# Even part of the post convolution computed once for a row and its mirrored row

## The diff under test

The even product is made for four rows only (and for row 32 in chunk 0). The second half of a chunk now holds the mirrored rows 61-4i to 64-4i (chunk 0: rows 61 to 63 and row 32), in rising order. Before the post product is added into the same PSUM slot, VectorE adds the even product, rows and columns turned, from PSUM to the mirrored rows' residual in `xs`; column 0 takes an add of its own. So TensorE's post product of a half waits for VectorE (`even_out`), and VectorE's add for TensorE (`even_mm`). The edge product and its additions are gone. The units of a post chunk are reordered: both even products, the next inverse transform, both post products. The attention weights (W) are folded in before the last column transform, and the last reduce chunk comes ahead of the first even product and inverse transform.

```diff
-SLOT_FREE = ("G", "EDGE", "G2", "PE")
+SLOT_FREE = ("G", "G2", "E0", "E1")
...
 def inverse_row(t, a):
-    return t + 32 * a
+    if a == 0:
+        return t
+    return S // 2 if t == 3 else 61 - t // 4 * 4 + t % 4
...
+        if g == 6:
+            order.append(("W", 0))
     order += [("D2", 7)]
     reduce_next(6)
-    order += [("D3", 6), ("D3", 7), ("W", 0), ("EDGE", 0), ("PE", 0), ("D4", 0)]
+    order += [("D3", 6), ("D3", 7)]
     reduce_next(7)
-    for i in range(NG):
-        order.append(("P0", i))
+    order += [("E0", 0), ("D4", 0), ("E1", 0), ("P0", 0), ("P1", 0), ("D4", 1)]
+    for i in range(1, NG):
+        order += [("E0", i), ("E1", i)]
         if i + 1 < NG:
             order.append(("D4", i + 1))
-        order.append(("P1", i))
+        order += [("P0", i), ("P1", i)]
...
+        ROW_BLOCKS = (((0, 0, 4), (CH // 2, 61, 3), (CH // 2 + 3 * S, S // 2, 1)), ((0, 0, 4), (CH // 2, 61, 4)))
...
+            def halves(t, b, i, half, own):
+                pairs = []
+                for first, row, n in ROW_BLOCKS[min(i, 1)]:
+                    row = row + (4 if row < S // 2 else -4) * i
+                    pairs.append((pixels(t, b, S * row, S * n)[:, 2 * half:2 * half + 2],
+                                  own[:, 2 * half:2 * half + 2, first:first + S * n]))
+                return pairs
...
                         for t in range(CT):
                             w = (wah[:, t, part], wal[:, t, part])
-                            split_product(dst[:, 0:CH // 2], w, [v[:, t, 4 * S * i:4 * S * (i + 1)] for v in (eh, el)],
-                                          first=(t == 0), last=False)
-                            top = S * (S // 2 - 4 * i) + S
-                            split_product(dst[:, CH // 2:CH], w, [v[:, t, top:top - CH // 2:-1] for v in (eh, el)],
-                                          first=False, last=False)
+                            mm = split_product(dst[:, 0:CH // 2], w,
+                                               [v[:, t, 4 * S * i:4 * S * (i + 1)] for v in (eh, el)],
+                                               first=(t == 0), last=False)
+                            if i == 0:
+                                mm = split_product(dst[:, CH - S:CH], w,
+                                                   [v[:, t, S * S // 2:S * S // 2 + S] for v in (eh, el)],
+                                                   first=False, last=False)
+                    mm.then_inc(even_mm, 1)
...
                 def post_conv(i, half):
                     k = slot((f"P{half}", i), last)
                     wait_emptied(pe, ("D4", i), b, last)
+                    pe.wait_ge(even_out, 2 * i + half + 1 + 2 * NCH * b)
...
-                        for o in range(KT):
-                            for t in range(CT):
-                                for w in (wah, wal):
-                                    mm = nc.tensor.matmul(psmall[:, 128 + 32 * o:160 + 32 * o],
-                                                          w[:, t, P * o:P * (o + 1)].bitcast(F32), edge[:, t, :],
-                                                          start=(t == 0 and w is wah), stop=(t == 1 and w is wal))
-                        mm.then_inc(edge_mm, 1)
...
+                    if kind in ("E0", "E1"):
+                        half, n = int(kind[1]), 3 if i == 0 else 4
+                        dve.wait_ge(res_full[half][i % 2], res_count(i, b))
+                        dve.wait_ge(even_mm, 2 * i + half + 1 + 2 * NCH * b)
+                        for m in range(2):
+                            src = pslot[:, slot((f"P{half}", i), last), CH * m:CH * (m + 1)].rearrange("p (h w) -> p h w", w=S)
+                            dst = xs[:, i % 2, 2 * half + m, CH // 2:CH].rearrange("p (h w) -> p h w", w=S)
+                            top = 3 - n if n < 4 else None
+                            nc.vector.tensor_tensor(dst[:, 0:n, 1:S], src[:, 3:top:-1, S - 1:0:-1], dst[:, 0:n, 1:S], ALU.add)
+                            add = nc.vector.tensor_tensor(dst[:, 0:n, 0], src[:, 3:top:-1, 0], dst[:, 0:n, 0], ALU.add)
+                        add.then_inc(even_out, 1)
...
                     elif kind in ("P0", "P1"):
                         half = int(kind[1])
-                        dve.wait_ge(res_full[half][i % 2], 32 * (i // 2 + 1) + RES_PER * b)
-                        if i == 0 and half == 0:
-                            dve.wait_ge(edge_out, b + 1)
-                        tiles = slice(2 * half, 2 * half + 2)
-                        low = xs[:, i % 2, tiles, CH // 2:CH:S]
-                        nc.vector.tensor_tensor(low, low, z0[:, tiles, 4 * i:4 * i + 4], ALU.add).then_inc(edge_added, 1)
-                        dve.wait_ge(edge_added, 2 * i + half + 1 + 2 * NCH * b)
+                        dve.wait_ge(res_full[half][i % 2], res_count(i, b))
+                        dve.wait_ge(even_out, 2 * i + half + 1 + 2 * NCH * b)
                         wait(u)
```

More of the change, by code:

```diff
@@ L173, in build @@
         xr = sb("xr", [P, CT, S + 2, S])
-        EW = (S // 2 + 1) * S + 2
+        EW = (S // 2 + 1) * S
         eh = sb("eh", [P, CT, EW], F32R)
@@ L201, in build @@
         im = sb("im", [P, CH])
-        edge = sb("edge", [P, CT, S // 2])
-        z0 = sb("z0", [P, KT, S // 2])
         attn = sb("attn", [P, CT, P])
@@ L280, in build @@
         f_high = sem("f_high")
[L281 to L284, removed]
+        even_mm = sem("even_mm")
+        even_out = sem("even_out")
         small = sem("small")
@@ L289, in build, with pixels @@
         exp_ready = sem("exp_ready")
+        ROW_BLOCKS = (((0, 0, 4), (CH // 2, 61, 3), (CH // 2 + 3 * S, S // 2, 1)), ((0, 0, 4), (CH // 2, 61, 4)))
+        def pixels(t, b, start, n):
+            return t[b].rearrange("(t p) h w -> p t (h w)", p=P)[:, :, start:start + n]
         def position(u, b, last):
@@ L317, in build @@
         SMALL_STEPS = {}
-        SMALL_NAMES = ["tot", "tsq", "edge0", "edge1", "nmaxed", "rn", "rnt", "rdiag0", "rdiag", "gplus", "gate",
+        SMALL_NAMES = ["tot", "tsq", "nmaxed", "rn", "rnt", "rdiag0", "rdiag", "gplus", "gate",
                        "scores", "nmax", "rsum", "attn"]
-        SMALL_WEIGHTS = [1, 1, 1, 1, 1, 1, 1, 1, 1, 1, 1, 19, 1, 1, 8]
+        SMALL_WEIGHTS = [1, 1, 1, 1, 1, 1, 1, 1, 1, 19, 1, 1, 8]
         at = 0
@@ L333, in e_block, with stored_count, res_count @@
             q = blk % 3
-            return (blk // 3, 1024 * q, 1024) if q < 2 else (blk // 3, 2048, S + 2)
+            return (blk // 3, 1024 * q, 1024) if q < 2 else (blk // 3, 2048, S)
         XS_PER = 16 * (NCH // 2)
-        RES_PER = 32 * (NCH // 2)
+        def stored_count(i, b):
+            return 32 * (i // 2 + 1) + (1 - i % 2) * 16 + (32 * (NCH // 2) + (1 - i % 2) * 16) * b
+        def res_count(i, b):
+            return 32 * (i // 2 + 1) + (1 - i % 2) * 16 + (32 * (NCH // 2) + (1 - i % 2) * 16) * b
         WR_PER = (2 * 16 + 16) * NG // NST
@@ L348, in _ @@
                 sp.dma_start(dst, src).then_inc(consts_in, 16)
-            def pixels(t, b, start, n):
-                return t[b].rearrange("(t p) h w -> p t (h w)", p=P)[:, :, start:start + n]
             def load_x(b, k):
@@ L359, in wait_x_split @@
                 sp.wait_ge(x_low, 2 * (k + 1) + 2 * NCH * b)
[L362 to L370, removed]
+            def halves(t, b, i, half, own):
[5 more added lines that the diff above has]
+                return pairs
             def load_res(b, k, half):
-                for a in range(2):
-                    sp.dma_start(summed(k, half, a), rows(x, b, k, half, a)).then_inc(res_full[half][k % 2], 16)
+                pairs = halves(x, b, k, half, xs[:, k % 2])
+                for src, dst in pairs:
+                    sp.dma_start(dst, src).then_inc(res_full[half][k % 2], 16)
             def write_rows(g, b, last):
@@ L452, in batch @@
                         wait_emptied(sp, (f"P{half}", k), b, last)
-                        for a in range(2):
-                            sp.dma_start(rows(out, b, k, half, a),
-                                         summed(k, half, a)).then_inc(stored[half][k % 2], 16)
+                        for dst, src in halves(out, b, k, half, xs[:, k % 2]):
+                            sp.dma_start(dst, src).then_inc(stored[half][k % 2], 16)
                         n = 2 * k + half - 1
@@ L459, in batch @@
                             kb, hb = n // 2, n % 2
-                            sp.wait_ge(stored[hb][kb % 2], 32 * (kb // 2 + 1) + RES_PER * b)
+                            sp.wait_ge(stored[hb][kb % 2], stored_count(kb, b))
                             load_res(b, kb + 2, hb)
@@ L464, in batch @@
                     for half in range(2):
-                        sp.wait_ge(stored[half][k], RES_PER * (b + 1))
+                        sp.wait_ge(stored[half][k], stored_count(NCH - 2 + k, b))
                     if more:
@@ L675, in batch @@
                         mm.then_inc(filled, 1)
```

(18 more changed lines are left out.)

## The program it belongs to

```python
xr = relu(batchnorm(depthwise3x3(reduce_w @ x)))           # 256 channels
fft_feat = fft2(xr, norm='ortho')
qkv = fft_feat.reshape(B, 8, 32, 4096)
attn = softmax(temperature * real(qn @ qn^T))               # qn: normed rows of qkv
out = ifft2(attn @ qkv.real, norm='ortho').real
g = sigmoid(gate_w2 @ relu(gate_w1 @ mean(xr)))
fwm = ifft2(fft_feat * fft2(g * xr)).real
y = post_w @ concat(out, fwm) + post_b + x                  # 512 channels
```

## Baseline

| | |
|---|---|
| time, median of 3 runs | 3889.22 us (3880.37 to 3890.39) |
| profiled execution, its own time | 3888.37 us |
| its span | 3886.6 us |
| TensorE (PE) busy | 3552.9 us, 91% |
| VectorE (DVE) busy | 2597.8 us, 67% |
| ScalarE (ACT) busy | 1870.5 us, 48% |
| mean granted TensorE clock | 0.956 of full |
| chain that ended last | PE 68%, ACT 12%, issue 9%, DVE 7%, DMA 4% |

### Profiler output for the unedited kernel

How to read it: one execution, slowest core, us unless ns; L and a number is a source line. 1 busy time by engine, 2 the same in 40 slices (tenths; PEclk the granted TensorE clock), 3 DMA queues, 4 the chain that set the end, 5 groups by cost and what they waited for, 6 DMA issues and landing times.

```text
span 3886.6 us, 57073 instructions
## 1 busy us (share of the span) xinstructions
PE 3552.9 (91%) x20384; PEld 2727.1 (70%) x20384; DVE 2597.8 (67%) x3609; ACT 1870.5 (48%) x2771; POOL 1.3 (0%) x8
## 2 busy tenths in 40 slices
PE   4499999999999999999999999999999999999989
PEld 3368586685967759577685866859677595776848
DVE  5668575775857659575685757857576595766823
ACT  4553635446264453735536354462644537355340
POOL 0000000000000000000000000000000000000000
PEclk8799999999999999999999999999999999999989
DMA  4245655455565555655456554555556556464545
GB/s 131 82 157 187 204 162 189 154 189 196 168 196 162 186 172 168 201 166 182 157 192 195 162 185 162 189 188 172 189 165 189 178 173 197 158 190 158 189 158 173
DMA packets 522013, 677.44 MB, mean 174 GB/s; under 512 B 29536, under 2 KB 422912, under 8 KB 521728
## 3 DMA queue, kind: packets, MB, share of 16 engines
q1 hardware_dynamic: 521728, 673.45, 53.7%
HBM read 404.90 MB, written 268.44 MB: 173 GB/s over the span
## 4 chain that ended last, share of the span: by engine, by line
PE 68%; ACT 12%; issue 9%; DVE 7%; DMA 4%; SPq 0%; ACTq 0%; DVEq 0%
PE pslot L495 53%; PE pslot L698 6%; DVE xr L941 3%; PE pslot L559 3%; PE psmall L683 2%; ACT staged L829 2%; PE pslot L577 2%; ACT pix L809 2%; DMA cols<-rows_to_columns 2%; DMA rows_to_columns<-staged 2%; ACT half_sq L832 1%; ACT padded L729 1%; ACT eh L813 1%; DVE Z L1055 1%; ACT staged L877 1%
## 5 line engine op out<-in xcount | busy, mean ns | idle before, releaser
L941 DVE SCALAR_TENSOR_TENSOR xr<-padded,dw_sb,xr 128x1024 f32<-128x1024 f32 x1024 | 1248.5, 1277 | 0.5
L495 PE MATMUL pslot<-eh,wah 128*128 128x256 f32 x2048 | 603.9, 295 | 0.0
L889 ACT ACTIVATE fxh<-pslot,gate 128x512 fp32r<-128x512 f32 x256 | 161.6, 682 | 916.0 <-PE pslot L698 778.2
L495 PE MATMUL pslot<-el,wah 128*128 128x256 f32 x2048 | 593.1, 290 | 0.0
L495 PE MATMUL pslot<-eh,wal 128*128 128x256 f32 x2048 | 591.9, 289 | 0.0
L928 DVE TENSOR_TENSOR fxl<-xs,fxh 128x1024 fp32r<-128x1024 f32 x256 | 307.8, 1222 | 325.6 <-ACT fxh L724 323.7
L1125 DVE SCALAR_TENSOR_TENSOR xs<-pslot,po_b,xs 128x512 f32<-128x512 f32 x512 | 360.8, 746 | 235.6 <-PE pslot L495 224.5
L495 PE MATMUL pslot<-fxh,wrh 128*128 128x512 f32 x1024 | 422.1, 412 | 42.2 <-DVE fxl L928 22.7
L724 ACT ACTIVATE fxh<-xs 128x1024 fp32r<-128x1024 f32 x256 | 269.3, 1059 | 327.7 <-PE pslot L495 325.7
L495 PE MATMUL pslot<-fxh,pwh 128*128 128x512 f32 x1024 | 408.5, 399 | 2.9 <-DVE fxl L1106 2.8
L495 PE MATMUL pslot<-fxl,wrh 128*128 128x512 f32 x1024 | 408.9, 399 | 0.0
(11 more groups left out here) (111 smaller groups left out, 4853.9 us busy)
## 6 DMA issues: line engine op xcount, KB each, us to landing
xs<-in_x SPq DMA_DIRECT2D x128, 1024.0 KB, 5.7
xs<-in_x SPq DMA_DIRECT2D x512, 256.0 KB, 3.1
out_y<-xs SPq DMA_DIRECT2D x512, 256.0 KB, 2.3
rows_to_columns<-staged SPq DMA_DIRECT2D x256, 256.0 KB, 3.6
cols<-rows_to_columns SPq DMA_DIRECT2D x128, 512.0 KB, 4.3
columns_to_rows<-staged SPq DMA_DIRECT2D x128, 512.0 KB, 3.2
pix<-columns_to_rows SPq DMA_DIRECT2D x128, 512.0 KB, 4.6
staged<-in_reduce_wt SPq DMA_DIRECT2D x1, 512.0 KB, 3.2
```

What stands on the lines that cost most here:

```text
L495: mm = nc.tensor.matmul(dst, w[a], v[c], start=first and n == 0, stop=last and n == 2, skip_group_check=True)
L889: a = nc.scalar.activation(fxh[:, CT * (i % 2) + t, :], pslot[:, k, CH * t:CH * (t + 1)], ACT.Copy, scale=gate[:, t:t + 1])
L941: nc.vector.scalar_tensor_tensor(out=conv_out(t, j), in0=conv_view(t, j, tap), scalar=dw_sb[:, t, tap:tap + 1], in1=conv_out(t, j), op0=AL ...
```

## Expected

TensorE set the pace before; afterwards VectorE's 13.15 us plus waiting makes 13.8 us a chunk with taps. About +5 us in each of 15 images, the last saving 25: 3889 + 75 - 25 = 3940 us, range 3865 to 4005.

## Timing with the edit

Run time went up by 4.0%.

| | before | after |
|---|---|---|
| time, median | 3887.53 us (4 runs) | 4040.65 us (4038.82 to 4043.86, 4 runs) |
| ratio after / before, 95% interval | | 1.0398 (1.0380 to 1.0416) |
| span of the profiled execution | 3886.6 us | 4037.0 us |
| TensorE busy | 3552.9 us | 3290.4 us |
| VectorE busy | 2597.8 us | 2757.3 us |

A forecast was written before the change was run, and what follows sets the result against it.

The forecast's parts named there:

- TensorE's saving: Post stage: dropping 24 even products takes 2.8 us off TensorE's 13.15 us, leaving about 10.3 us for a chunk.
- The last image: The one image without taps: it saves about 25 us.
- the middle chunks: Post-stage chunks with taps: 13.8 us each, from VectorE's 13.15 us plus waiting for the post product.
- the eight turned adds: VectorE, each post chunk: about 0.4 us for 252 elements, column add 0.1 us more; 2.0 us in all.
- chunk 0 was costed as a sum of VectorE's work, like the others: Post stage: 13.8 us for each chunk with taps, no separate figure for the first; some 7 us more an image.
- the clock: TensorE, idling twice in a chunk, may get a lower clock; no time given, only the range widened upwards.
- the edge matmuls: Ahead of the first inverse transform: 5.72 us of them go, but the transform still waits for its transfer.
- the start: Beginning of the post stage: four taps and a reduce chunk move ahead, first post product 0 to 5 us sooner.
- the earlier attention weights: Folded in earlier, in a busy stage: may cost 1 us.
- VectorE's added work: VectorE, each post chunk: 0.56 us of edge adds out, 2.0 us of eight adds in, coming to 13.15 us.

## Afterwards

### Why the prediction was wrong

It had forecast 3940 us, in a range up to 4005, and slower; the direction came true, the size did not (4040.65 us, +4.0% against +1.3%).

**The main cause.** After the change TensorE and VectorE wait for each other at two places. At the start of the post stage an even product waits for a PSUM slot that VectorE empties only behind four taps; and every post product waits for VectorE's turned add, which itself stands behind the taps. With the emptying work of that one slot moved ahead of the taps the kernel took 3990.1 us. With the post product's wait left out, and the same number and size of adds on VectorE, it took 3934.21 us. With both edits it took 3847.6 us, 193 us below the change and 1% below the kernel before.

**Right: TensorE's saving is real and shows only where VectorE is idle.** The last image, without taps, had been given 25 us and fell by 25.5 us (202.7 to 177.2); there a chunk takes 10.7 us instead of 13.15. The 15 others each got 11.8 us longer.

**Right in number, in part by luck: the middle chunks.** A chunk with taps had been put at 13.8 us, from 13.15 us of VectorE's work and some 0.65 us of waiting for the post product. Chunks 3 to 5 measured 13.85 us, of 12.8 us of work and a wait of 1.06 us: the eight turned adds cost 1.59 us, not 2.0, and the wait was larger, and the two errors cancelled. Before, these chunks took 13.15 us at TensorE's pace. Chunks 1 and 2, which the forecast had at that pace too, took 11.7 and 11.8 us before, at VectorE's, and 14.2 and 13.9 us after.

**The step that failed: chunk 0 was costed as a sum of VectorE's work, like the others.** "I take 13.8 us for each chunk with taps" would make 96.6 us of the seven steps from the first output add of chunk 0 to that of chunk 7. They took 107.4 us, and 8.0 of the 10.8 us too many lie in the first step: put level with before (14.1 us), it measured 21.8. The order of units is another one there, and the engines take turns: four taps, 1.3 us of VectorE work that frees the slot (the low half of the filtered image), 2.25 us of even product, 2.8 us of inverse transform, 2.8 us of post product, with only 1.6 us of turned adds and the next low half on VectorE meanwhile. Moving one pair of VectorE instructions ahead of the taps made the step 17.6 us and the kernel 51 us faster. In all, from the first output add to the last an image got 14.3 us longer instead of 7.

**The second step that failed: the clock was named but not priced.** The forecast used it only to widen the range. TensorE was granted the lower of its two levels (1.2 and 2.4 GHz) behind several idle stretches of 2.2 to 5.8 us: ahead of the first inverse transform (5.8 us idle, then 3.8 us for 1.8 us of work), in the stall of chunk 0, and ahead of the last chunk's post product (5.1 us idle, then 0.43 us from one matmul to the next instead of 0.23). Time at the low level rose from 344 to 636 us. Filler matmuls in TensorE's idle stretches brought 68 us back (3972.64 us) and cut the step to the last chunk from 15.9 to 14.3 us. "The default state is throttled, and activity releases the throttle", the Trainium skill says (TensorE: Matmul & The Clock Gate, "What's actually happening"); the trace agrees, 3.8 us against 1.8 us behind matmuls without a gap. This share overlaps with the main cause only in part. With both waits away the time at the low level was 482 us, so some of the gaps come from the waits. The gap ahead of the first inverse transform does not: it ends with the transfer of the transform's input and stayed at 5.6 us with both waits away. Before, the edge matmuls and an even product had filled it: the clock was lower there for as long (6.8 us in a middle image), but the transform behind them took 1.8 us. The forecast had reckoned the edge matmuls as work that goes away and had put the slower transform behind the gap at nothing.

**Half right: the start.** The first output add had been put 0 to 5 us sooner and the earlier attention weights at 1 us in cost. From the end of the last column transform to the first output add 3.4 us were saved, and the stages ahead of it took 1.8 us more (1.0 us of that is a larger overlap with the image before). That part of the loss no run took apart.

**What it was not: VectorE's added work by itself.** With the large turned adds left out and the waits kept a single run took 4027.86 us, 13 us less of a loss of 153. VectorE then waited up to 2.5 us for the copy behind the next inverse transform. But that work bounds what can be won: with both waits away chunks 1 and 2 still took 13.1 and 13.4 us, against 11.7 and 11.8 before the change. The Trainium skill (VectorE: DVE Perf Modes, "The perf-mode tier table") puts a two-tensor fp32 operation at the same plain rate from PSUM and from SBUF; the runs agree, 408 ns for 252 elements from PSUM and 414 ns from SBUF.

What stays open is how 1% of gain with both waits away could be had with a right result: the run read a constant in place of the even product. It wasn't tried. Nor was the new order of units taken apart beyond the one pair of instructions that was moved; with both waits away the step from chunk 0 to chunk 1 was still 16.8 us, against 14.1 us before the change.

### What to carry to other kernels

When work moves from a full engine to one that is nearly as full, add up each engine's work and then walk the order of the first and the last round by themselves: which instruction frees the buffer, and what stands ahead of it in its queue. A handshake between two in-order engines puts the whole product behind it in series with whatever stands ahead of the answer; here a chunk with taps became 0.7 us longer where TensorE was at its full clock all along, although 2.8 us of matmuls were saved in it, and the chunk with the late slot 7.7 us. Put the short instruction that another engine waits for ahead of long independent work, and give idle TensorE time a price beyond its length, since the matmuls behind it may run at half rate (here 0.43 us apart instead of 0.23). Work that is taken out may have filled a wait: look at what runs behind it.

### What the chip showed beside that

- An fp32 matmul of 128 columns (not fp32r) is recorded as two and took 9.91 / 44 = 0.225 us at the full clock; an fp32r one of 256 columns passes in 0.12 us.
- Filling TensorE's gaps with useless matmuls made the kernel faster (4040.65 to 3972.64 us), although one of them ran 0.4 us past its gap; fillers twice as long made it slower (4132.52 us).
- Two edits that won 51 and 106 us alone won 193 together.
